# Attention stage of a graph network: the last of eleven chunks of columns in two parts of 60 and 42, and one column of each of the first ten fetched row by row by SyncE

**Trace summary.** The page is one execution under the profiler, slowest core; times in us unless marked ns, Lnnn a source line. Parts: engine busy times, 40 slices in busy tenths (PEclk is TensorE's granted clock), DMA queues, the critical chain, the costliest instruction groups (busy, mean ns, idle before and its releaser), DMA issues. The chain is left out here.

```text
span 6276.4 us, 89530 instructions
## 1 busy us (share of the span) xinstructions
PE 4241.8 (68%) x16383; PEld 3301.4 (53%) x16384; DVE 3314.8 (53%) x6619; ACT 645.2 (10%) x1572; POOL 4285.4 (68%) x4440
## 2 busy tenths in 40 slices
PE   0255565556655686666666666667789999999926
PEld 0143444444444464444444444445678888888825
DVE  4666665566565565566666666667812222222236
ACT  2000000000000010000000000000532222222214
POOL 6477777777777725777777777774057777777752
PEclk6577778787778788777778788778679999999968
DMA  3333333333333333333333333333532222222259
GB/s 123 112 110 105 106 106 106 106 106 107 106 106 114 106 98 107 108 108 107 108 107 107 107 108 107 107 106 108 164 109 52 68 69 67 68 60 76 60 180 353
DMA packets 372233, 679.83 MB, mean 108 GB/s; under 512 B 99269, under 2 KB 242428, under 8 KB 370409
## 3 DMA queue, kind: packets, MB, share of 16 engines
q0 software_dynamic: 190912, 424.12, 24.9%
q1 hardware_dynamic: 156658, 216.62, 10.2%
q10 hardware_dynamic: 24278, 35.42, 1.6%
HBM read 544.27 MB, written 133.16 MB: 108 GB/s over the span
## 5 line engine op out<-in xcount | busy, mean ns | idle before, releaser
L1020 POOL DMA_INDIRECT v_got<-rows,gnn_idx x1544 | 1459.8, 945 | 608.7 <-issue 470.3
L1020 POOL DMA_INDIRECT u_got<-rows,gnn_idx x1544 | 1490.9, 966 | 470.4 <-issue 470.4
L1541 PE MATMUL ps<-u_got,u_hot 128*128 x3328 | 1151.9, 508 | 799.1 <-issue 366.0
L1254 PE MATMUL ps<-v_got,v_hot 128*128 x3328 | 1139.4, 505 | 673.4 <-DVE Z L1224 336.2
L1541 PEld LDWEIGHTS ps<-u_got,u_hot 128*128 128x128 f32 x3328 | 802.2, 252 | 1143.2 <-issue 1003.3
L2020 POOL DMA_INDIRECT a_got<-rows,ffn_idx x1122 | 1079.5, 962 | 341.9 <-issue 341.9
L1254 PEld LDWEIGHTS ps<-v_got,v_hot 128*128 128x128 f32 x3328 | 800.8, 251 | 942.4 <-issue 803.3
L1350 DVE TENSOR_TENSOR Z<-Z,ps 128x256 f32 x1664 | 698.8, 420 | 784.1 <-PE ps L1541 602.5
L1224 DVE TENSOR_TENSOR Z<-Z,ps 128x256 f32 x1664 | 698.8, 420 | 714.3 <-PE ps L1254 532.7
L2123 PE MATMUL ps<-a_xt,a_w 128*128 128x256 f32 x3136 | 703.3, 380 | 8.7 <-DMA a_b2r<-in_L_ffn_b 8.7
L2134 PE MATMUL ps<-a_w,a_hid 128*128 128x256 f32 x3136 | 700.8, 379 | 0.0
(11 more groups left out here) (408 smaller groups left out, 2859.2 us busy)
## 6 DMA issues: line engine op xcount, KB each, us to landing
made<-a_y SPq DMA_DIRECT2D x49, 1024.0 KB, 4.6
g_y<-made SPq DMA_DIRECT2D x49, 1024.0 KB, 14.7
u_got<-rows ACTq DMA_DIRECT2D x1728, 1.0 KB
v_got<-rows ACTq DMA_DIRECT2D x1728, 1.0 KB
u_got<-rows,gnn_idx POOLq DMA_INDIRECT x1544
v_got<-rows,gnn_idx POOLq DMA_INDIRECT x1544
u_got<-rows SPq DMA_DIRECT2D x1344, 1.0 KB
v_got<-rows SPq DMA_DIRECT2D x1344, 1.0 KB
```

The source lines that it names most:

```text
L1020: nc.gpsimd.indirect_dma_start(out=got[:, g % SLOTS * QT + j, :], out_offset=None, in_=table, in_offset=bass.IndirectOffsetOnAxis(ap=idx[: ...
L1254: m = nc.tensor.matmul(part[:, s % 2, j, :], hot[:, s % 4, j, :], got[:, bass.ds(slots[j], 1), :], start=True, stop=True)
L1541: m = nc.tensor.matmul(part[:, k % 2, j, :], hot[:, k % 4, j, :], got[:, bass.ds(slots[j], 1), :], start=True, stop=True)
```

**Timings so far.**

| | us |
|---|---|
| median of 3 executions | 6293.95 |
| lowest and highest | 6281.04, 6295.19 |
| the profiled execution: its own time | 6278.15 |
| the profiled execution: span of the trace | 6276.4 |
| granted clock, mean of the span | 0.817 |
| `attend` in the trace, from about 4562 us to 6055 us; `combine` behind it | about 1493 and 221 |
| PE busy from 5000 us to 5900 us | 900.0 of 900 |
| two successive group stores of SyncE in `attend` (5260.87 and 5288.94 us) | 28.07 apart |

**Task.**

```python
h = (x_flat @ W_gat).reshape(M, HEADS, NUM_EXPERTS)          # 4 heads, 4 experts
a_src = (h * att_src).sum(-1)
a_dst = (h * att_dst).sum(-1)
e = leaky_relu(a_src[src] + a_dst[dst], negative_slope=0.2)  # per edge
e_max = segment_max(e, dst, num_segments=M)
ee = exp(e - e_max[dst])
denom = segment_sum(ee, dst, num_segments=M)
agg = segment_sum(h[src] * (ee / (denom[dst] + 1e-16))[:, :, None], dst)
scores = layernorm(agg.reshape(M, 16) + b_gat).reshape(M, 4, 4).mean(1)
topk_s, topk_i = top_k(scores, 2); w = softmax(topk_s)
out = sum_e gate_e * (gelu(x @ W1[e] + b1[e]) @ W2[e] + b2[e])   # gate_e from w, 0 if not chosen
```

**Modification.** The last chunk of 102 columns becomes two chunks of 60 and 42 columns, so that there are twelve. In each of the first ten chunks GpSimd fetches 101 columns. The node numbers of the last column of each of them are brought onto one partition by ten DMAs of SyncE, and SyncE fetches the 128 rows of such a column with one DMA each, 32 of them ahead of the wait of a group, in four groups per chunk. All vector operations take the width of their chunk.

```diff
@@ -1935,7 +1935,11 @@
 
 
 CW = 102
-CHUNKS = SC // CW
+SHORT = (60, 42)
+WIDTHS = (CW,) * (SC // CW - 1) + SHORT
+CHUNKS = len(WIDTHS)
+LONG = CHUNKS - len(SHORT)
+LONE_GROUPS = 4
 DEEP = 3
 XT = 2
 
@@ -1951,7 +1955,7 @@
     head, head_row, dst0, whole = ends
     CH = HEADS + HG
     groups = NW // XT
-    assert CHUNKS * CW == SC and begins_at(CHUNKS - 2) + 2 < groups
+    assert sum(WIDTHS) == SC and begins_at(LONG - 1) + 2 < groups
     with ExitStack() as ctx:
         def sb(name, shape, dt=F32):
             return ctx.enter_context(nc.sbuf_tensor("a_" + name, shape, dt))
@@ -2004,7 +2008,12 @@
         s_st = [sem("st0"), sem("st1")]
         s_in = [sem("in0"), sem("in1")]
         s_made = [sem("made0"), sem("made1")]
+        listed = sb("listed", [1, LONG * P], I32)
+        s_listed, s_pass = sem("listed"), sem("pass")
+        s_lone = [sem(f"lone{k}") for k in range(DEEP)]
         by_row = places.rearrange("(p n) d -> p n d", n=SC)
+        def part(k):
+            return slice(sum(WIDTHS[:k]), sum(WIDTHS[:k + 1]))
         with nc.Block() as block:
             @block.gpsimd
             def _(pool):
@@ -2015,8 +2024,8 @@
                 for k in range(CHUNKS):
                     if k >= DEEP:
                         pool.wait_ge(s_use, k - DEEP + 1)
-                    for j in range(CW):
-                        at = k * CW + j
+                    for j in range(CW - 1 if k < LONG else WIDTHS[k]):
+                        at = sum(WIDTHS[:k]) + j
                         nc.gpsimd.indirect_dma_start(
                             out=got[:, k % DEEP, j, :], out_offset=None, in_=table,
                             in_offset=bass.IndirectOffsetOnAxis(ap=idx[:, at:at + 1], axis=0)).then_inc(s_got[k], 16)
@@ -2040,8 +2049,31 @@
                     sp.dma_start(b1c[:, :, :], b1.rearrange("e (k p) -> p e k", p=P)).then_inc(s_w, 16)
                 sp.dma_start(b2r[:, :, :].rearrange("p e d -> p (e d)"),
                              b2.rearrange("(a e) d -> a (e d)", a=1).to_broadcast([P, NE * D])).then_inc(s_w, 16)
+                with nc.allow_non_contiguous_dma(reason="indices of ten columns onto one partition"):
+                    for k in range(LONG):
+                        at = (k + 1) * CW - 1
+                        sp.dma_start(listed[0:1, k * P:(k + 1) * P].rearrange("a (p b) -> a p b", b=1),
+                                     idx[:, at:at + 1].bitcast(I32)).then_inc(s_listed, 16)
+                sp.wait_ge(s_listed, 16 * LONG)
+                sp.sem_inc(s_pass)
+
+                def lone_rows(k, part):
+
+                    if part == 0 and k >= DEEP:
+                        sp.wait_ge(s_use, k - DEEP + 1)
+                        sp.sem_inc(s_pass)
+                    each = P // LONE_GROUPS
+                    for p0 in range(part * each, (part + 1) * each, TOGETHER):
+                        nodes = nc.values_load_multi_w_load_instructions(
+                            listed[0:1, k * P + p0:k * P + p0 + TOGETHER], engines=[mybir.EngineType.SP], min_val=0, max_val=NP - 1,
+                            skip_runtime_bounds_check_because="an entry of the list is a node")[1]
+                        for p, node in enumerate(nodes):
+                            sp.dma_start(got[p0 + p:p0 + p + 1, k % DEEP, CW - 1, :], table[bass.ds(node, 1), :]).then_inc(s_lone[k % DEEP], 16)
+                lone_at = {k * 9 // 2 + part: (k, part) for k in range(LONG) for part in range(LONE_GROUPS)}
                 for k in range(groups):
                     s = k % 2
+                    if k in lone_at:
+                        lone_rows(*lone_at[k])
                     sp.wait_ge(s_copied, (k + 1) * NE)
                     sp.dma_start(made[k * XT * P:(k + 1) * XT * P, :].rearrange("(t p) d -> p t d", p=P),
                                  y[:, s, :, :, :].rearrange("p t e d -> p t (e d)")).then_inc(s_made[s], 16)
@@ -2055,13 +2087,13 @@
             def _(act):
                 def store(k):
                     act.wait_ge(s_row, k + 1)
-                    act.dma_start(by_row[:, k * CW:(k + 1) * CW, :], rows[:, k % 2, :, :]).then_inc(s_st[k % 2], 16)
+                    act.dma_start(by_row[:, part(k), :], rows[:, k % 2, 0:WIDTHS[k], :]).then_inc(s_st[k % 2], 16)
 
                 def exponents(k):
                     if k:
                         store(k - 1)
                     act.wait_ge(s_gap, k + 1)
-                    nc.scalar.activation(expo[:, k % 2, :, :, :], gaps[:, k % 2, :, :, :], ACT.Exp).then_inc(s_exp, 1)
+                    nc.scalar.activation(expo[:, k % 2, :, 0:WIDTHS[k], :], gaps[:, k % 2, :, 0:WIDTHS[k], :], ACT.Exp).then_inc(s_exp, 1)
                 chunk = 0
                 for k in range(groups):
                     for e in range(NE):
@@ -2075,11 +2107,12 @@
                                 m = nc.scalar.activation(hid[:, e % 2, f, :, :], up[:, g, a, :, :], ACT.Gelu,
                                                          bias=b1c[:, e, f:f + 1])
                             m.then_inc(s_hid, 1)
-                        if chunk < CHUNKS - 1 and k == begins_at(chunk) + 1 and e == 0:
+                        if chunk < LONG and k == begins_at(chunk) + 1 and e == 0:
                             exponents(chunk)
                             chunk += 1
-                assert chunk == CHUNKS - 1
-                exponents(chunk)
+                assert chunk == LONG
+                for chunk in range(LONG, CHUNKS):
+                    exponents(chunk)
                 store(chunk)
                 act.wait_ge(s_st[0], 16 * ((CHUNKS + 1) // 2))
                 act.wait_ge(s_st[1], 16 * (CHUNKS // 2))
...
                 def take_own(k):
 
-                    dve.wait_ge(s_got[k], 16 * CW)
-                    me.link(v.tensor_tensor(own[:, :, :], got[:, k % DEEP, :, CH:ROW], by_head(begins[:, part(k)]), ALU.mult))
+                    w = WIDTHS[k]
+                    dve.wait_ge(s_got[k], 16 * (CW - 1 if k < LONG else w))
+                    if k < LONG:
+                        dve.wait_ge(s_lone[k % DEEP], (k // DEEP + 1) * (16 * P))
+                    me.link(v.tensor_tensor(own[:, 0:w, :], got[:, k % DEEP, 0:w, CH:ROW], by_head(begins[:, part(k)], w), ALU.mult))
                     for h in range(HEADS):
-                        before = first_dst[:, CH + h:CH + h + 1] if k == 0 else adst[:, 1 - k % 2, CW - 1, h:h + 1]
-                        me.did(v.tensor_tensor_scan(adst[:, k % 2, :, h], same[:, part(k)], own[:, :, h], before,
+                        last = WIDTHS[k - 1] - 1
+                        before = first_dst[:, CH + h:CH + h + 1] if k == 0 else adst[:, 1 - k % 2, last, h:h + 1]
+                        me.did(v.tensor_tensor_scan(adst[:, k % 2, 0:w, h], same[:, part(k)], own[:, 0:w, h], before,
                                                     ALU.mult, ALU.add))
                     me.settle()
 
...
                 def sum_up(k, lo, hi):
 
-                    s, o = k % 2, 1 - k % 2
+                    s, o, w = k % 2, 1 - k % 2, WIDTHS[k]
                     for r in range(lo, hi):
                         h = (r if r < HEADS else (r - HEADS) // NE)
-                        new = expo[:, s, 1, :, h] if r < HEADS else msg[:, :, r - HEADS]
-                        before = 0.0 if k == 0 else rows[:, o, CW - 1, r:r + 1]
-                        me.did(v.tensor_tensor_scan(rows[:, s, :, r], expo[:, s, 0, :, h], new, before, ALU.mult, ALU.add))
+                        new = expo[:, s, 1, 0:w, h] if r < HEADS else msg[:, 0:w, r - HEADS]
+                        before = 0.0 if k == 0 else rows[:, o, WIDTHS[k - 1] - 1, r:r + 1]
+                        me.did(v.tensor_tensor_scan(rows[:, s, 0:w, r], expo[:, s, 0, 0:w, h], new, before, ALU.mult, ALU.add))
                     me.settle()
                     if hi == CH:
                         dve.sem_inc(s_row)
@@ -2274,14 +2308,15 @@
                                         ALU.add).then_inc(s_copied, 1)
                         if e == 1 and k + 1 < groups:
                             take_turned(k + 1)
-                        if chunk < CHUNKS - 1 and k >= begins_at(chunk):
+                        if chunk < LONG and k >= begins_at(chunk):
                             n = (k - begins_at(chunk)) * NE + e
                             piece(chunk, n)
                             if n == 10:
                                 chunk += 1
-                assert chunk == CHUNKS - 1
-                for n in range(11):
-                    piece(chunk, n)
+                assert chunk == LONG
+                for chunk in range(LONG, CHUNKS):
+                    for n in range(11):
+                        piece(chunk, n)
 
                 s = chunk % 2
 
...
```

More of the change, by code:

```diff
@@ L2159, in _, with by_head, by_expert @@
                 v = nc.vector
[L2161 to L2165, removed]
+                def by_head(x, w):
```

(44 more changed lines are left out.)

**Estimate beforehand.** The prediction took GpSimd's gather, not the dense layers, to end the attention stage, with the last chunk exposed behind it. Savings of 12.7, 6.4 and 1 us made -20 us: 6272 us, between 6259 and 6287 us.

**Outcome.** Run time stayed within half a per cent, down by 0.35%.

The kernel with the change takes 6273.78 us (median of 7 executions, 6261.57 to 6274.95), the one before beside it 6295.19 us (7 executions). The ratio is 0.9965, with a 95% interval of 0.9954 to 0.9977: faster by 0.35%; the medians lie 21.4 us apart. The forecast was 6272 us. In 21 other executions the kernel before took 6281.22 us, 14 us less than here, so small differences are taken only between kernels that were timed beside each other.

What follows compares the result with a forecast made beforehand.

Steps and rivals of the forecast that it cites:

- the ten fetches: End of the attention stage: GpSimd's gather loses ten columns at 1.27 us each, 12.7 us.
- 6.1 us of fixed cost and 10.8 us that go with the width: Last chunk behind the gather: of 16.9 us, 60/102 of the width-dependent part, 6.4 us, goes away.
- Perhaps 1 us: Final store of the last chunk: being smaller, it saves perhaps 1 us.
- -20 us: Whole change: -12.7 for GpSimd's columns, -6.4 for the shorter last chunk, -1 for the store.
- 12 us for 32 rows in a group: SyncE in a group of 28 us: 32 row fetches at 0.37 us each stay hidden, plus loads of node numbers.
- strongest way to slower: SyncE in the groups: 32 rows take 33.09 us, 5 us over a group; about 6470 us; slower by over 0.3%: 0.08.
- about 2 us ahead of the last rows: VectorE's 60 columns: about 12.5 us of work, done at 6002.6 us; last chunk's rows due about 6004.6.
- nearly the next bound: Dense layers in the attention stage: with VectorE's 60 columns hidden, only 2 us of slack are left.

**Why the prediction was right.**

**What set the end was the gather, and its relief came through.** The main cause of the gain is that GpSimd issues ten fetches fewer in the stream that ended last: before the change VectorE sat idle for 27.20 us behind the dense layers until the last column's rows came. The prediction took the ten fetches as 12.7 us. From the first to the last fetch the stage went from 1420.2 to 1408.4 us, 11.9 us less. With SyncE's ten columns alone, and the last chunk left whole, the kernel took 0.19% less (ratio 0.9981, 0.9972 to 0.9990), 12 us. This is the larger half of the outcome. In the one profiled execution of that kernel the gather was only 5.8 us shorter; there each fetch took 3 ns more, and those that run beside VectorE 3.0 us more in all, while the changed kernel has the same rows of SyncE and the full 11.9 us. The Trainium skill, Perfetto Trace Analysis, section DMA Optimizations, says that where descriptor generation is the limit, balancing DMAs across engines that can issue them may help. The trace agrees, with GpSimd at one fetch each 1.25 us to the end and 11.9 us gained.

**The exposed chunk is shorter.** Behind the gather lay a whole chunk of 102 columns, 16.9 us with nothing beside it. The prediction split it into 6.1 us of fixed cost and 10.8 us that go with the width, and took off 60/102 of the latter, 6.4 us. The work on 42 columns lasted 10.45 us, 6.46 us less, and that on 60 columns 12.35 us; the line through the three widths has 5.9 us fixed, so the split in two terms was right and not only its sum. With the last chunk in two parts and no fetches by SyncE the kernel's ratio was 0.9987 (0.9978 to 0.9996), 8 us.

**The smaller store was worth more than said.** "Perhaps 1 us" measured 1.74 us (4.65 to 2.91 us from the store to what waited for it).

**The sum.** -20 us were forecast; inside the stage the trace shows 19.8 us (1461.2 to 1441.4 us), and the timed executions 0.35%, 21 to 22 us. The gather's term was 0.8 us too large and the store's 0.7 us too small, so part of the agreement is cancellation. The 12.7 us used the mean of 1.27 us for a fetch, which contains slow fetches that the change does not remove; nearly all take 1.25 us. What the fetches take above 0.944 us each adds up to 20.4 us in the stage before and to 21.0 us after. That the time in itself, 6273.78 us, lies so near to 6272 us is in part luck: the kernel before took 6295.19 us beside the changed one and 6281.22 us on another occasion.

**Two sizes on the side were off, and only slack hid them.** First, the prediction gave SyncE 12 us for 32 rows in a group, from six fetches of a convolution, and no number for the loads of node numbers; with them it was 15.5 to 17.9 us, with some 2.5 us for the first loads ahead of the rows. A group lasts 28.07 us and stayed so. The prediction's strongest way to slower, a SyncE that does not keep up, is real but lies further on: with 64 rows a group instead of 32 two stores of SyncE lay 35.85 us and more apart, TensorE waited 219 us for its input in place of 9, and the kernel took 6549.47 us. Second, the 60 columns were to be done about 2 us ahead of the last rows; the margin was 0.64 us. Their work took 12.35 us, as forecast 12.5, but the dense layers ended 2.6 us later in the stage than before. The two traces show where these 2.6 us arose:

- 0.8 us: SyncE's load of the first biases, `a_b1c`, took 8.74 us to issue in place of 7.91.
- 0.9 us: the first product waits for the next load, the second biases `a_b2r`, and began 4.73 us after that was issued in place of 3.80. So it began 19.3 us behind the first fetch in place of 17.4 us.
- 0.75 us: the first 32 products took 10.12 us in place of 9.37; in both traces they begin at a granted clock of 0.50 and end at 1.00.

The ten extra DMAs, which bring node numbers onto one partition, are issued directly behind `a_b2r` and can have had a part in the second piece only. Behind the issue of `a_b2r` the product came after 3.5 and 3.8 us in the two kernels without such DMAs, and after 4.1 to 5.3 us in the four with them. That makes them the likely cause of that piece, but it was not tried on its own. Why the other two arose stays open.

**What bounds the stage now.** The prediction called the dense layers nearly the next bound. With ten further fetches taken away from the last chunk the gather ended 12.3 us earlier and the last chunk's work began only 2.3 us earlier, directly behind the 60 columns. Gather and dense layers now end together, so the next relief of GpSimd alone brings almost nothing.

**What to carry to other kernels.**

Where a long stream of fetches and a long stream of arithmetic run side by side, find which of the two ends last and by how much: that distance, here 27 us, is all that moving work off the later one can give, before the other takes over. The work that needs the last fetch lies bare behind it, so make the last portion small, and size the portion before it so that it ends when the last rows come. In the two sizes tried here, work handed to a helper engine cost nothing while it fitted into the helper's period and cost in full when it did not, so compare its measured time per period with the period before doubling it.

**What the runs showed of the hardware.**

Some of GpSimd's fetches become slower when VectorE works beside them. Alone they take 0.94 us. The strongest case is VectorE's product `a_msg` of a whole chunk, 1.85 us long, with both operands in SBUF. Timeline of the changed kernel:

```profile
5930.35 1.85 DVE L2245 TENSOR_TENSOR a_msg<-a_got,a_expo 128x1632 f32<-128x1632 f32 x1
5930.48 2.53 POOL L2029 DMA_INDIRECT a_got<-rows,ffn_idx  x1 [0.30 <-issue]
```

The fetch began 0.13 us behind the product and ended 0.81 us behind its end. This happens once in each of the ten long chunks: the ten fetches took 2.02 to 2.53 us, and each ended 0.81 to 0.82 us after the product did. A fetch that was already under way when the product began was not slowed: five such fetches took 0.94 us. These ten long fetches make 13.3 of the 21.0 us by which the fetches of the stage exceed 0.944 us each. As the gather sets the end of the stage, this is as much as ten fetches cost. `a_y`, which has one operand in PSUM, does nothing of the kind: the 171 fetches beside it alone took 0.94 us in the mean and 0.96 at most.

VectorE's smaller operations cost less, up to 0.3 us a fetch in the long chunks. During its work on the 60 columns single fetches took up to 1.17 us:

```profile
5998.45 1.04 DVE L2226 TENSOR_TENSOR_SCAN a_most<-a_fresh,a_most,a_e 128x60 f32<-128x60 f32 x4
5998.56 1.03 POOL L2029 DMA_INDIRECT a_got<-rows,ffn_idx  x1 [0.30 <-issue]
5999.52 0.41 DVE L2233 TENSOR_TENSOR a_gaps<-a_e,a_most 128x240 f32<-128x240 f32 x1
5999.85 0.40 DVE L2234 TENSOR_TENSOR a_gaps<-a_most 128x240 f32<-128x240 f32 x1
5999.89 1.17 POOL L2029 DMA_INDIRECT a_got<-rows,ffn_idx  x1 [0.31 <-issue]
...
6001.37 0.94 POOL L2029 DMA_INDIRECT a_got<-rows,ffn_idx  x1 [0.30 <-issue]
6001.42 1.16 DVE L2245 TENSOR_TENSOR a_msg<-a_got,a_expo 128x960 f32<-128x960 f32 x1 [0.25 <-ACT a_expo L2096]
6002.61 0.94 POOL L2029 DMA_INDIRECT a_got<-rows,ffn_idx  x1 [0.30 <-issue]
6002.72 1.07 DVE L2256 TENSOR_TENSOR_SCAN a_rows<-a_expo,a_rows 128x60 f32<-128x60 f32 x4
```

With the last chunk in two parts and SyncE fetching nothing, the same three fetches beside the start of the 60 columns' work took 1.08, 1.04 and 1.17 us, so it is VectorE's work and not SyncE's rows; with the last chunk whole, VectorE idle at that time, they stayed at 0.95 us or less. In the changed kernel these delays add up to about half a us, and they fall on the fetches that set the end. The Trainium skill, SBUF — State Buffer, section Who interferes with whom, says that only the port pair shared by VectorE and GpSimd causes contention, as an exclusive lock. The trace agrees that the two engines meet, with 0.04 to 0.23 us for a fetch beside the small operations on the 60 columns and 1.1 to 1.6 us beside the large product, where a fetch is held until the product is over. What the gather would gain with that product cut into smaller pieces was not tried.
